# Causal attention: normalising with the query on the partition, between two turns

### What does this kernel compute?

```
q_lr = einsum('bhtd,hdr->bhtr', split_heads(x @ Wq.T + bq), Wq_lsr)
k_lr = einsum('bhtd,hdr->bhtr', split_heads(x @ Wk.T + bk), Wk_lsr)
scores = einsum('bhir,bhjr->bhij', q_lr, k_lr) / sqrt(32)
scores = where(causal_mask, -inf, scores)
attn = softmax(scores, axis=-1)
y = einsum('bhij,bhjd->bhid', attn, v)
out = y.transpose(0, 2, 1, 3).reshape(4, 512, 256) @ Wo.T + bo
x = layernorm(x + out)
```

### What does the change do?

VectorE now multiplies the turned outcome itself, still in PSUM with the query on the partition, by the reciprocals, which it reads broadcast over the 32 columns of each head; the product `oN` goes to SBUF and is turned back. The bank is freed after this product, not after the reciprocal. The second turn's outcome is then the normalised operand, and ScalarE copies it from PSUM to `oT`. VectorE's copy that spreads the reciprocals and its product behind the second turn are gone. TensorE's instructions keep their number and shapes.

```diff
-        shareB = sb("shareB", [P, LT, P])
+        oN = sb("oN", [P, LT, P])
...
-                        mm = pe.transpose(psX[:, t * P:(t + 1) * P], shareB[:, t, :], ident[:])
+                        mm = pe.transpose(psX[:, t * P:(t + 1) * P], oN[:, t, :], ident[:])
...
+                def keep_scaled(q, number):
+                    act.wait_ge(x_full, number + 1)
+                    act.copy(oT[:, q % NG, :], psX[:]).then_inc(x_free, 1)
+
...
+                    if n >= 8 and u % 8 == 5:
+                        keep_scaled(n // 8 - 1, numbers[n, "expand"])
...
                     dve.wait_ge(share_ready, q + 1)
+                    dve.tensor_tensor(oN[:].rearrange("p t (i c) -> p (t i) c", c=SLOT),
+                                      psX[:].rearrange("p (i c) -> p i c", c=SLOT),
+                                      share[:].unsqueeze(2).broadcast_to([P, LT * QH, SLOT]), ALU.mult).then_inc(spread, 1)
+                    dve.wait_ge(spread, q + 1)
                     dve.nop().then_inc(x_free, 1)
-                    dve.tensor_copy(shareB[:].rearrange("p t (i c) -> p (t i) c", c=SLOT),
-                                    share[:].unsqueeze(2).broadcast_to([P, LT * QH, SLOT])).then_inc(spread, 1)
-
-                def scale_out(q, number):
-                    dve.wait_ge(x_full, number + 1)
-                    dve.tensor_tensor(oT[:, q % NG, :], oE[:, q % 2, :], psX[:], ALU.mult).then_inc(x_free, 1)
...
-                        elif o == 5:
-                            scale_out(q, numbers[n, "expand"])
```

### Where does the old version spend its time?

How to read it: one execution, slowest core, us unless ns; L and a number is a source line. 1 busy time by engine, 2 the same in 40 slices (tenths; PEclk the granted TensorE clock), 3 DMA queues, 4 the chain that set the end, 5 groups by cost and what they waited for, 6 DMA issues and landing times. The chain is left out here.

```text
span 2730.0 us, 46981 instructions
## 1 busy us (share of the span) xinstructions
PE 2431.0 (89%) x18466; PEld 1468.1 (54%) x18466; DVE 1752.3 (64%) x3198; ACT 1356.3 (50%) x2386; POOL 1149.8 (42%) x612
## 2 busy tenths in 40 slices
PE   5989999999998779999898799999979897788899
PEld 2334344343443334454545588999944555577557
DVE  2789989999899947787777641111145657467533
ACT  4566575665656437767675431111236666332331
POOL 2789889889898913434343301222120000200030
PEclk8989999999998999999999899999989999899999
DMA  5030230312304063534344334555320000200030
GB/s 222 1 131 15 109 117 23 124 41 99 124 9 162 0 177 70 95 82 96 77 81 99 68 131 170 184 177 189 125 77 1 1 1 1 86 17 2 1 110 32
DMA packets 125819, 227.16 MB, mean 83 GB/s; under 512 B 7616, under 2 KB 97216, under 8 KB 109472
## 3 DMA queue, kind: packets, MB, share of 16 engines
q1 hardware_dynamic: 121856, 213.91, 25.1%
q0 software_dynamic: 3744, 10.23, 1.0%
HBM read 201.70 MB, written 22.41 MB: 82 GB/s over the span
## 5 line engine op out<-in xcount | busy, mean ns | idle before, releaser
L208 POOL TENSOR_TENSOR m_h<-m_h,m_bc 128x1024 f32<-128x1024 f32 x256 | 611.9, 2408 | 81.1 <-DVE m_h L521 81.1
L521 DVE TENSOR_TENSOR_SCAN m_h<-m_da,m_h 128x1024 f32<-128x1024 f32 x256 | 578.2, 2275 | 42.9 <-ACT m_da L411 42.9
L281 PE MATMUL m_psy<-m_h,m_ident 128*128 128x512 f32 x1024 | 495.8, 617 | 23.6 <-POOL m_h L208 23.6
L411 ACT ACTIVATE m_da<-x_rows,m_a_neg 128x511 f32<-128x511 f32 x512 | 330.7, 680 | 158.1 <-DVE m_h L521 154.9
L281 PEld LDWEIGHTS m_psy<-m_h,m_ident 128*128 128x128 f32 x1024 | 197.0, 197 | 293.7 <-issue 238.5
L940 POOL TENSOR_SCALAR c_pr<-c_pr,c_share 128x512 f32<-128x512 f32 x128 | 200.0, 1563 | 363.0 <-DVE c_share L1222 363.0
L508 DVE TENSOR_TENSOR m_h<-m_dtx,m_bc 128x1024 f32<-128x1024 f32 x192 | 231.8, 1208 | 28.1 <-PE m_psy L281 21.7
L227 PE MATMUL m_rot<-early_ctx,early_w 128*128 128x512 f32 x240 | 132.2, 679 | 62.7 <-ACT m_gz L387 43.8
L1105 ACT ACTIVATE c_pr<-c_pr,c_low 128x512 f32<-128x512 f32 x256 | 180.9, 707 | 2.9 <-DVE c_low L1214 2.7
L986 PE MATMUL c_psS<-c_kT,c_qT 64*128 64x512 f32 x512 | 146.6, 650 | 33.0 <-DVE c_low L1214 29.1
L1111 ACT ACTIVATE c_pr<-c_pr,c_share 128x512 f32<-128x512 f32 x128 | 92.3, 721 | 160.3 <-DVE c_share L1222 159.8
(11 more groups left out here) (396 smaller groups left out, 3960.5 us busy)
## 6 DMA issues: line engine op xcount, KB each, us to landing
m_bc<-bc_dram SPq DMA_DIRECT2D x32, 2048.0 KB, 7.6
e_up<-in_up SPq DMA_DIRECT2D x39, 1024.0 KB, 5.0
c_vr<-v_dram SPq DMA_DIRECT2D x128, 256.0 KB, 5.1
v_dram<-c_stage SPq DMA_DIRECT2D x32, 256.0 KB, 2.1
e_down<-in_down SPq DMA_DIRECT2D x8, 1024.0 KB, 12.5
e_down<-y_dram SPq DMA_DIRECT2D x8, 512.0 KB, 7.9
h_w<-in_w SPq DMA_DIRECT2D x2, 2048.0 KB, 13.6
m_taps<-in_taps SPq DMA_DIRECT2D x1, 2560.0 KB, 12.0
```

What stands on the lines that cost most here:

```text
L208: pool.tensor_tensor(hq, hq, bc[:, 1, NP * s:NP * (s + 1), :], ALU.mult).then_inc(p_ready, 1)
L281: mm = pe.matmul(bank, ident[:], h[:, n % HB, e, :], start=False, stop=(s == NG - 1 and e == NP - 1))
L411: ins = act.activation(da[:, n % 2, e, at:at + L - 1], dt[:, u, j, at:at + L - 1], ACT.Exp, scale=a_neg[:, u, j, NP * s + e:NP * s + e + 1])
L521: dve.tensor_tensor_scan(flat, decay, flat, 0.0, ALU.mult, ALU.add).then_inc(scanned, 1)
```

### What were the times without the change?

| | us |
|---|---|
| time, median of 3 runs | 2732.24 (2730.52 to 2733.12) |
| the profiled execution: time | 2731.79 |
| the profiled execution: span of the core | 2730.0 |
| 2100 to 2150 us of the span, inside the stage: PE busy | 45.45 |
| the same: DVE busy | 31.95 |
| the same: ACT busy | 30.60 |
| 2250 to 2300 us, the last batch: PE busy | 40.09 |
| the same: DVE busy | 34.20 |
| the same: ACT busy | 29.53 |

### What did the forecast say?

No one engine binds: VectorE's row maxima and TensorE's scores wait for each other. Losses of 0.1 us in 8 groups, 2.8 us in 7 and 0.15 us in the last make 3.7 us, cut to 2.5: 2734.7 us, between 2729.5 and 2739.0.

### What happened to the run time?

New time over old: 1.0063, so slower.

The changed kernel takes 2750.13 us (median of 5 runs, 2745.72 to 2753.46) against 2732.24 us. The ratio is 1.0063, with a 95% interval from 1.0048 to 1.0078: it is 13 to 21 us slower. The profiled execution took 2751.59 us.

A forecast was written before the change was run, and what follows sets the result against it.

The forecast's parts named there:

- the side forecast: Whole kernel: slower than before, 2734.7 us; chances 0.10 faster, 0.70 within 0.2%, 0.20 slower.
- the sum: Attention stage: 0.1 us lost in each of 8 groups, 2.8 us in 7, 0.15 us in the last; 3.7 us.
- The delay of the scores: Behind VectorE's moved product: the next row maximum, and the scores waiting for it, come about 0.4 us later.
- the longer product: On VectorE between the two turns: the product is 0.25 us longer than the copy it replaces.
- the wait: VectorE waits for its product's end before freeing the bank; the like wait behind the reciprocal showed a 0.14 us gap.
- The product itself: On VectorE where the copy stood: one product reading the same bank and 512 columns takes about 0.68 us.
- The 0.1 us for groups with nothing more for TensorE: In 8 groups without output product, projection or turns of x following: about 0.1 us is lost each.
- VectorE's lost product pays most of the delay back: Behind the second turn: removing the old 0.68 us product lets the next row maximum start at most 0.3 to 0.4 us sooner.
- a cut for slack: On the summed loss: some of the 3.7 us vanishes in slack, so 2.5 us is taken.
- ScalarE's copy fits into its idle time: On ScalarE: its copy, about 0.57 us, fits into the 0.94 us it sat idle for TensorE.
- the product that VectorE was spared behind the second turn: On VectorE: the old 0.68 us product stood largely in the time of the scores, so removing it pays back only part.

### Why was the prediction wrong?

The prediction was 2734.7 us with a range up to 2739.0 us; the time is 2750.13 us, on the side forecast, but with a loss of 17.9 us instead of 2.5 us.

**The main cause of the measured outcome.** VectorE's product between the two turns (transpositions on TensorE), with VectorE's wait for its end, lets the next row maximum start later, and TensorE's scores, which wait for it, come later in nearly every group. From ScalarE's first copy of the attention output to its sixteenth, one a group, there are 15 steps; they took 306.0 us instead of 287.9 us. Of the 18.1 us more, 6.9 us are from the later order of work itself, and 11.2 us from TensorE's clock, which falls to its lower level eight times where it had stood at 1.00. The split is shown by the changed kernel with three extra matmuls, whose result is overwritten, in the gap ahead of the scores: with the same order and more work it took 2738.7 us against 2751.0 us for the change alone on the same chip, the clock fell once, and those steps took 294.8 us. All of the 11.2 us lie in the seven steps in which the clock of the changed kernel fell.

**The step that failed: the sum held TensorE's clock constant.** The prediction added up delays per group at the full clock and had no term for the clock, which stood at 1.00 through the stage before the change. That 1.00 didn't hold for the new order of work. Before the change TensorE idled 0.51 or 0.60 us ahead of these scores and the clock held; with 0.88 or 0.97 us it fell in seven of the steps, each then 1.4 to 4.0 us longer instead of about 0.45 us. The Trainium skill (TensorE: Matmul & The Clock Gate, section "A second HAM failure mode: psum-queue depth-cycling") tells of a bf16 kernel whose short idle times between groups of matmuls were frequent enough to make the clock swing between its two levels. This case agrees in part: idle times of 0.86 and 0.97 us stood ahead of the fall at 2106 us, where they had been 0.86 and 0.60 us before; but the same idle times went with a single fall in the trace with VectorE's copy in place of ScalarE's.

**The delay of the scores was put a little too low, and its reach far too low.** It was put at 0.4 us: 0.25 us for the longer product and 0.14 us for the wait. Measured were 0.52 us up to the scores in a typical group (2.62 us behind the reciprocal instead of 2.10 us) and 0.88 us in the worst. The wait was the term that was too small: with the bank freed ahead of the product, and so without the wait, the scores came 2.37 us behind the reciprocal, so it costs about 0.25 us. That kernel took 2739.3 us against 2734.3 us, and its undisturbed steps were 0.13 to 0.27 us longer than before, so the wait is about half of the undisturbed 0.5 us. The product itself took 0.69 us, as said. The Trainium skill (VectorE: DVE Perf Modes, the section on the TRN2 errata) has 691 ns measured for a float32 addition of two tensors at 512 elements. The product's 16 instances here have a median of 691 ns as well.

**The 0.1 us for groups with nothing more for TensorE was too small.** It assumed that VectorE's lost product pays most of the delay back where no projection or output product follows. But TensorE's next turns stand right behind the scores, so the delay is handed on there too: with the clock held up by the three extra matmuls, 13 of the 15 steps are 0.38 to 0.53 us longer than before. The later order of work measured 6.9 us over the 15 steps, where the sum had 3.7 us, and 2.5 us after a cut for slack that these steps don't show.

**What held.** ScalarE's copy fits into its idle time: with the copy given to ScalarE alone and the normalising product left out, the kernel took 2730.5 us against 2734.3 us, no difference clear of the noise. And the product that VectorE was spared behind the second turn had cost little, since it stood beside the scores: that kernel didn't have it either, and in the changed kernel with VectorE copying in its place the steps were still only 0.5 us longer than before.

**What stays open.** What makes the clock fall. With the bank freed early the idle time ahead of the scores was 0.51 to 0.61 us, as before the change, and the clock still fell four times in the execution that was traced. With VectorE doing the copy the idle time was 0.88 to 0.97 us, and the clock fell only once in the traced execution. Nor is it told apart whether it was the idle time, or that TensorE made only turns from one set of scores to the next (4.6 us instead of 4.1 us in the group at 2106 us): the three extra matmuls that held the clock filled idle time and were no turns. And that kernel with VectorE's copy took 2748.1 us, 13.8 us over before, of which its trace shows 9.3 us in these steps; the rest has no shown cause.

### What carries over to other kernels?

Where two engines wait for each other in turn, look not at how much work a change takes off an engine but at what stands between a result and the engine that waits for it: 0.43 us less work for VectorE in each group cost time, because 0.26 us more work, and a wait, stood ahead of the row maximum. Free a buffer without waiting for one's own last reader if the next writer already waits for that reader; here that took back more than half of the loss. And where TensorE's work comes in short bursts with idle time between them, a granted clock of 1.00 need not last: price what half of it would cost before lengthening an idle time.

### What did the runs show of the hardware?

With 0.37 us more idle time ahead of the scores in most groups, the clock went from no fall to eight in 300 us, and in two executions the falls came in the same groups. With VectorE making the copy, the same idle times went with one fall. Three matmuls of no use, 0.83 us a group, made the kernel 12.3 us faster.

A wait of VectorE for its own last instruction wasn't free: with the wait and the signal behind it, VectorE's next work started 0.25 us after the product's end; before the change, with nothing to wait for, it started 0.08 us before the end of the copy ahead of it.

Ahead of the changed instructions, where all these kernels have the same program, the time varied as well: the first copy of the attention output came at 2058.5, 2060.7, 2062.8, 2065.3, 2066.7 and 2075.1 us in traces of kernels that differ only behind that point. A single trace's span therefore doesn't tell two of them apart, while the steps inside the stage do.
